# A home for every gate/up weight tile, plain fp32 down products, and routing through PSUM

## The edit

Every gate/up tile has its own home: `up_hi` of 16 tiles, and 16 raw tiles in whose place the remainder is written. Transfers wait for no split; the order becomes up e, down e-5, a bias pair at every second step. Down products are plain fp32 for all experts, without their splits. The logits, the top indices and the one-hot table are read or written in PSUM; the subtraction moves into the exponential's bias and the division into the multiplication. On VectorE the work of an expert ends before the next one's begins.

```diff
 HIGH_AT, HIGH_TAIL = (2, 4, 6), 2
-BIAS_GROUP, BIAS_AFTER = 2, 4
-RAW = 4
-SPLIT = 10
+BIAS_GROUP, BIAS_LAG, BIAS_RING = 2, 4, 14
+UP_EARLY = 12
 DOWN_EARLY = 6
 ROOT_AT = 6
-UP_LEAD = 4
-DN_SPLIT, DN_RING, DN_AHEAD = 5, 6, 4
-UP_PAUSES = (2, 6)
+DOWN_LAG = 5
 LAG, LAG_FROM = 3, 8
...
         down_b = sb("down_b", [E, C])
-        w_up = [sb(f"w_up{i}", [P, CC, 2 * D]) for i in range(RAW)]
+        until_split = ctx.enter_context(ExitStack())
+        w_up = [sb(f"w_up{e}", [P, CC, 2 * D], F32, until_split) for e in range(UP_EARLY)]
+        until_split.close()
+        up_lo = [sb(f"up_lo{e}", [P, CC, 2 * D], F32R) for e in range(UP_EARLY)]
         w_dn = [sb(f"w_dn{i}", [P, CC, C]) for i in range(DOWN_EARLY)]
-        bias = sb("bias", [P, E, 2 * D])
-        up_hi = [sb(f"up_hi{i}", [P, CC, 2 * D], F32R) for i in range(SPLIT)]
-        up_lo = [sb(f"up_lo{i}", [P, CC, 2 * D], F32R) for i in range(SPLIT)]
+        bias = sb("bias", [P, BIAS_RING, 2 * D])
+        up_hi = [sb(f"up_hi{e}", [P, CC, 2 * D], F32R) for e in range(E)]
         warm = sb("warm", [P, 512], BF16)
...
         zT_lo = sb("zT_lo", [P, CC, P], F32R)
-        logits = sb("logits", [P, E])
         top_val = sb("top_val", [P, 8])
-        top_idx = sb("top_idx", [P, 8], U32)
-        top_idx_f = sb("top_idx_f", [P, TOPK])
-        top_rel = sb("top_rel", [P, TOPK])
+        top_neg = sb("top_neg", [P, 1])
         top_exp = sb("top_exp", [P, TOPK])
...
         top_inv = sb("top_inv", [P, 1])
-        top_w = sb("top_w", [P, TOPK])
-        top_hot = sb("top_hot", [P, TOPK, E])
         top_hot_w = sb("top_hot_w", [P, TOPK, E])
...
         hid_t = [sb(f"hid_t{i}", [P, CC, P]) for i in range(2)]
-        hid_hi = [sb(f"hid_hi{i}", [P, CC, P], F32R) for i in range(2)]
-        hid_lo = [sb(f"hid_lo{i}", [P, CC, P], F32R) for i in range(2)]
-        dn_hi = [sb(f"dn_hi{i}", [P, CC, C], F32R) for i in range(DN_RING)]
-        dn_lo = [sb(f"dn_lo{i}", [P, CC, C], F32R) for i in range(DN_RING)]
         y_stats = sb("y_stats", [P, 6])
...
         y_out = sb("y_out", [P, C])
+        until_split = ctx.enter_context(ExitStack())
+        w_up += [sb(f"w_up{e}", [P, CC, 2 * D], F32, until_split) for e in range(UP_EARLY, E)]
+        until_split.close()
+        up_lo += [sb(f"up_lo{e}", [P, CC, 2 * D], F32R) for e in range(UP_EARLY, E)]
...
         b_acc = bank[4]
+        top_idx = bank[5][:, 0:8].bitcast(U32)
+        top_hot = bank[5][:, 8:8 + TOPK * E].rearrange("p (r e) -> p r e", r=TOPK)
...
             def load_up(e):
-                sp.dma_start(w_up[e % RAW][:, :, :], a["w_up"][e].rearrange("p (c n) -> p c n", c=CC)).then_inc(up_in[e], 16)
+                sp.dma_start(w_up[e][:, :, :], a["w_up"][e].rearrange("p (c n) -> p c n", c=CC)).then_inc(up_in[e], 16)
...
                 rows = slice(g * BIAS_GROUP, (g + 1) * BIAS_GROUP)
-                sp.dma_start(bias[:, rows, :], a["gu_b"][:, rows, :].broadcast_to([P, BIAS_GROUP, 2 * D])).then_inc(bias_in[g], 16)
+                first = g * BIAS_GROUP % BIAS_RING
+                if g * BIAS_GROUP >= BIAS_RING:
+                    sp.wait_ge(s["up_biased"], (g + 1) * BIAS_GROUP - BIAS_RING)
+                sp.dma_start(bias[:, first:first + BIAS_GROUP, :], a["gu_b"][:, rows, :].broadcast_to([P, BIAS_GROUP, 2 * D])).then_inc(bias_in[g], 16)
...
             sp.dma_start(down_b[:, :], a["down_b"]).then_inc(s["down_b_in"], 16)
-            for e in range(2, E):
-                if e >= RAW:
-
-                    sp.wait_ge(s["up_split"], e - RAW + 1)
-                load_up(e)
-                if e - 2 == DOWN_EARLY:
+            for e in range(2, E + DOWN_LAG):
+                if e == UP_EARLY:
+
+                    sp.wait_ge(s["proj_done"], 1)
+                if e < E:
+                    load_up(e)
+                d = e - DOWN_LAG
+                if d == DOWN_EARLY:
                     sp.wait_ge(s["s_done"], SCORE_TILES)
-                load_down(e - 2)
-                if 0 <= e - BIAS_AFTER < E // BIAS_GROUP:
-                    load_bias(e - BIAS_AFTER)
-            load_down(E - 2)
-            load_down(E - 1)
+                if d >= 0:
+                    load_down(d)
+                g = e - BIAS_LAG
+                if g >= 0 and g % BIAS_GROUP == 0 and g < E:
+                    load_bias(g // BIAS_GROUP)
             sp.wait_ge(s["y_out_ready"], 1)
...
                     pe.wait_ge(s["hid_t_ready"], e - 1)
-                if e - 2 >= DN_SPLIT:
-                    pe.wait_ge(s["hid_lo_ready"], e - 1 - DN_SPLIT)
                 for c in range(CC):
...
                 pe.wait_ge(s["hid_t_ready"], e + 1)
-                k = e % 2
-                if e < DN_SPLIT:
-                    pe.wait_ge(dn_in[e], 16)
-                    terms = ((hid_t[k], w_dn[e]),)
-                else:
-                    pe.wait_ge(s["dn_split"], e - DN_SPLIT + 1)
-                    hi, lo = dn_hi[e % DN_RING], dn_lo[e % DN_RING]
-                    terms = ((hid_hi[k], hi), (hid_hi[k], lo), (hid_lo[k], hi))
-                for i, (h, w) in enumerate(terms):
-                    if i == 2:
-                        pe.wait_ge(s["hid_lo_ready"], e - DN_SPLIT + 1)
-                    for c in range(CC):
-                        m = pe.matmul(b_acc[:, 0:C], h[:, c, :], w[:, c, :], start=e == 0 and c == 0,
-                                      stop=e == E - 1 and i == 2 and c == CC - 1)
+                pe.wait_ge(dn_in[e], 16)
+                for c in range(CC):
+                    m = pe.matmul(b_acc[:, 0:C], hid_t[e % 2][:, c, :], w_dn[e][:, c, :], start=e == 0 and c == 0,
+                                  stop=e == E - 1 and c == CC - 1)
                 m.then_inc(s["down_done"], 1)
...
                 act.wait_ge(up_in[e], 16)
-                if e >= SPLIT:
-                    act.wait_ge(s["gu_done"], e - SPLIT + 1)
-                act.activation(up_hi[e % SPLIT][:, :, :], w_up[e % RAW][:, :, :], ACT.Copy).then_inc(s["up_hi_ready"], 1)
+                act.activation(up_hi[e][:, :, :], w_up[e][:, :, :], ACT.Copy).then_inc(s["up_hi_ready"], 1)
...
                 early += 1
-            act.wait_ge(s["logits_done"], 1)
-            act.activation(logits[:, :], b_logits[:, 0:E], ACT.Copy).then_inc(s["logits_ready"], 1)
-            act.wait_ge(s["top_rel_ready"], 1)
-            act.activation(top_exp[:, :], top_rel[:, :], ACT.Exp).then_inc(s["top_exp_ready"], 1)
+            act.wait_ge(s["top_val_ready"], 1)
+            act.wait_ge(s["top_neg_ready"], 1)
+            act.activation(top_exp[:, :], top_val[:, 0:TOPK], ACT.Exp, bias=top_neg[:, :]).then_inc(s["top_exp_ready"], 1)
...
                     act.wait_ge(s["down_done"], e - 1)
-                to = (hid_t if e < DN_SPLIT else hid_hi)[e % 2]
-                act.activation(to[:, :, :], b_ht[e % 2][:, 0:C].rearrange("p (c n) -> p c n", c=CC), ACT.Copy).then_inc(s["hid_t_ready"], 1)
-
-            def down_high(e):
-                act.wait_ge(dn_in[e], 16)
-                if e - DN_RING >= DN_SPLIT:
-
-                    act.wait_ge(s["down_done"], e - DN_RING + 1)
-                elif e == DN_SPLIT:
-
-                    act.wait_ge(s["proj_done"], 1)
-                act.activation(dn_hi[e % DN_RING][:, :, :], w_dn[e][:, :, :], ACT.Copy).then_inc(s["dn_hi_ready"], 1)
+                act.activation(hid_t[e % 2][:, :, :], b_ht[e % 2][:, 0:C].rearrange("p (c n) -> p c n", c=CC), ACT.Copy).then_inc(s["hid_t_ready"], 1)
...
                     glu(e)
-                up = e + ahead - sum(p < e for p in UP_PAUSES)
-                if up < E and e not in UP_PAUSES:
-                    up_high(up)
-                if DN_SPLIT <= e + DN_AHEAD < E:
-                    down_high(e + DN_AHEAD)
+                if e + ahead < E:
+                    up_high(e + ahead)
...
-            dve.wait_ge(s["logits_ready"], 1)
-            dve.max(top_val[:, :], logits[:, :]).then_inc(s["top_val_ready"], 1)
+            dve.wait_ge(s["logits_done"], 1)
+            dve.max(top_val[:, :], b_logits[:, 0:E]).then_inc(s["top_val_ready"], 1)
+            dve.tensor_reduce(top_neg[:, :], b_logits[:, 0:E], AX.X, ALU.max, negate=True).then_inc(s["top_neg_ready"], 1)
             dve.wait_ge(s["top_val_ready"], 1)
-            dve.tensor_tensor(top_rel[:, :], top_val[:, 0:TOPK], top_val[:, 0:1].broadcast_to([P, TOPK]), ALU.subtract
-                              ).then_inc(s["top_rel_ready"], 1)
-            dve.max_index(top_idx[:, :], top_val[:, :], logits[:, :]).then_inc(s["top_idx_ready"], 1)
+            dve.max_index(top_idx, top_val[:, :], b_logits[:, 0:E]).then_inc(s["top_idx_ready"], 1)
             add_bias(0)
             dve.wait_ge(s["top_idx_ready"], 1)
-            dve.tensor_copy(top_idx_f[:, :], top_idx[:, 0:TOPK]).then_inc(s["top_idx_f_ready"], 1)
+            dve.wait_ge(s["experts_ready"], 1)
+            dve.tensor_tensor(top_hot, expert_no[:, :].rearrange("p (o e) -> p o e", o=1).broadcast_to([P, TOPK, E]),
```

(69 more changed lines are left out.)

## The computation

```python
# x: 128 tokens x 256 of a core; E = 16 experts, D = 256, TOP_K = 4, all fp32
logits = x @ router_weight.T + router_bias
top_val, top_idx = jax.lax.top_k(logits, TOP_K)
top_val = jax.nn.softmax(top_val, axis=-1)
router_scores = zeros_like(logits).at[arange(T)[:, None], top_idx].set(top_val)
gate_up = einsum('th,ehd->etd', x, gate_up_proj) + gate_up_proj_bias[:, None, :]
gate, up = minimum(gate_up[..., ::2], 7.0), clip(gate_up[..., 1::2], -7.0, 7.0)
glu = gate * sigmoid(gate * 1.702)
out = einsum('etd,edh->eth', (up + 1.0) * glu, down_proj) + down_proj_bias[:, None, :]
out = (out * router_scores.T[:, :, None]).sum(axis=0)
y = layernorm(x + out)
```

## Baseline

| | before |
|---|---|
| time, median of 3 (lowest to highest) | 89.58 us (89.26 to 98.6) |
| profiled execution: its time, span of the slowest core | 89.45 us, 87.3 us |
| spans of the 8 cores | 84.9 to 87.3 us |
| busy PE, DVE, ACT, POOL | 73.1, 57.7, 46.2, 56.5 us |
| granted clock 30 to 40, 40 to 50, 50 to 60, 60 to 80 us | 0.94, 0.74, 0.92, 1.00 |
| DMA share 30 to 40, 40 to 50, 50 to 60, 60 to 70 us | 1.03, 1.00, 0.84, 0.28 |
| POOL up_lo x16, dn_lo x11: busy, mean | 38.0 us, 2378 ns; 14.1 us, 1289 ns |
| ACT up_hi x15, dn_hi x11: busy, mean | 16.2 us, 1082 ns; 6.9 us, 624 ns |
| DVE mean per expert: two bias adds, two bounds, hid | 428, 422, 414, 414, 474 ns |
| ACT gelu per expert, mean | 380 ns |

### One profiled run, no edit

One profiled execution on the slowest core, in us unless ns is written; L12 is line 12 of the kernel. 1 busy time (PEld: TensorE's weight loads), 2 busy tenths in 40 slices (PEclk: granted clock), 3 DMA queues, 4 the chain that ended last, 5 costly groups with the idle time before them and its releaser, 6 DMA issues.

```text
span 87.3 us, 1364 instructions; the slowest of 8 cores (84.9 to 87.3 us)
## 1 busy us (share of the span) xinstructions
PE 73.1 (84%) x395; PEld 57.6 (66%) x397; DVE 57.7 (66%) x148; ACT 46.2 (53%) x106; POOL 56.5 (65%) x47
## 2 busy tenths in 40 slices
PE   4965699999999996999008999999999999999900
PEld 1352536999998553886006778888998988887800
DVE  4346666977954124104999978777789999999440
ACT  2401869999960131404393938899594444343200
POOL 6003898097799019485519299999999999950030
PEclk9999957999998589999975569999999999999996
DMA  1978999989999999999999997797800000000001
GB/s 12 208 210 274 279 285 327 366 240 248 335 297 284 360 353 262 319 369 329 284 294 316 360 343 262 275 155 251 312 8 0 0 0 11 0 0 0 0 0 60
DMA packets 7208, 18.09 MB, mean 207 GB/s; under 512 B 1042, under 2 KB 1954, under 8 KB 7202
## 3 DMA queue, kind: packets, MB, share of 16 engines
q1 hardware_dynamic: 6914, 17.80, 66.1%
q10 hardware_dynamic: 288, 0.22, 1.1%
HBM read 17.88 MB, written 0.13 MB: 206 GB/s over the span
## 4 chain that ended last, share of the span: by engine, by line
PE 45%; DMA 21%; ACT 12%; DVE 8%; issue 6%; POOL 3%; POOLq 1%; SPq 0%; DVEq 0%
PE bank L389 20%; DMA w_up<-in_w_up 15%; PE bank L426 15%; ACT probs L502 8%; DMA w_q<-in_w_q 6%; PE bank L409 5%; ACT up_hi L461 3%; POOL up_lo L802 3%; PE bank L339 1%; PE bank L315 1%; DVE bank L682 1%; DVE neg_max L622 1%; PE bank L449 1%; PE bank L447 1%; ACT parts L475 1%
## 5 line engine op out<-in xcount | busy, mean ns | idle before, releaser
L802 POOL TENSOR_TENSOR up_lo<-w_up,up_hi 128x1024 fp32r<-128x1024 f32 x16 | 38.0, 2378 | 9.5 <-ACT up_hi L461 9.2
L461 ACT ACTIVATE up_hi<-w_up 128x1024 fp32r<-128x1024 f32 x15 | 16.2, 1082 | 8.5 <-DMA w_up<-in_w_up 8.4
L819 POOL TENSOR_TENSOR dn_lo<-w_dn,dn_hi 128x512 fp32r<-128x512 f32 x11 | 14.1, 1289 | 1.8 <-ACT dn_hi L552 1.8
L389 PE MATMUL bank<-up_hi,zT_hi 128*128 128x512 f32 x32 | 11.6, 446 | 0.3 <-ACT zT_hi L516 0.3
L389 PE MATMUL bank<-up_hi,zT_lo 128*128 128x512 f32 x32 | 10.5, 411 | 0.0
L389 PE MATMUL bank<-up_lo,zT_hi 128*128 128x512 f32 x32 | 10.4, 407 | 0.0
L502 ACT ACTIVATE probs<-bank,neg_max 128x128 f32<-128x128 f32 x32 | 9.1, 478 | 0.8 <-DVE neg_max L622 0.8
L552 ACT ACTIVATE dn_hi<-w_dn 128x512 fp32r<-128x512 f32 x11 | 6.9, 624 | 4.5 <-PE bank L426 4.4
L304 PE MATMUL bank<-warm 128*128 128x512 bf16 x23 | 8.1, 484 | 1.2 <-DVE warm L577 1.2
L746 DVE SCALAR_TENSOR_TENSOR hid<-up,scores,bank 128x256 f32<-128x256 f32 x16 | 7.6, 474 | 1.8 <-ACT bank L534 1.8
L282 PEld LDWEIGHTS bank<-v_one,probs_t 128*128 128x128 f32 x64 | 8.2, 192 | 0.3
(11 more groups left out here) (114 smaller groups left out, 126.1 us busy)
## 6 DMA issues: line engine op xcount, KB each, us to landing
w_up<-in_w_up SPq DMA_DIRECT2D x16, 512.0 KB, 9.7
w_dn<-in_w_dn SPq DMA_DIRECT2D x16, 256.0 KB, 10.6
bias<-in_gu_b SPq DMA_DIRECT2D x8, 512.0 KB, 12.4
w_q<-in_w_q SPq DMA_DIRECT2D x1, 256.0 KB, 4.9
w_o<-in_w_o SPq DMA_DIRECT2D x1, 256.0 KB, 9.3
xT<-in_x_t SPq DMA_DIRECT2D x1, 192.0 KB, 3.1
kv_tab<-in_kv_tab ACTq DMA_DIRECT2D x1, 152.5 KB, 3.3
x_own<-in_x_own SPq DMA_DIRECT2D x1, 128.0 KB, 9.5
```

What stands on the lines that cost most here:

```text
L389: m = pe.matmul(b[:, :], zt[:, c, :], w[k][:, c, :], start=i == 0 and c == 0, stop=i == 2 and c == CC - 1)
L461: act.activation(up_hi[e % SPLIT][:, :, :], w_up[e % RAW][:, :, :], ACT.Copy).then_inc(s["up_hi_ready"], 1)
L802: pool.tensor_tensor(up_lo[e % SPLIT][:, :, :], w_up[e % RAW][:, :, :], up_hi[e % SPLIT][:, :, :].bitcast(F32), ALU.subtract).then_inc(s[" ...
L819: pool.tensor_tensor(dn_lo[e % DN_RING][:, :, :], w_dn[e][:, :, :], dn_hi[e % DN_RING][:, :, :].bitcast(F32), ALU.subtract).then_inc(s["dn ...
```

## On the chip

Slower: a run takes 1.3% more time than it did.

| | before | after |
|---|---|---|
| time, median of 22 runs (lowest) | 89.0 us (87.95) | 90.8 us (89.17) |
| ratio after to before, 95% interval | | 1.013 [1.008, 1.018] |
| profiled execution: its time, span | 89.45 us, 87.3 us | 91.46 us, 89.7 us |
| spans of the 8 cores | 84.9 to 87.3 us | 84.2 to 89.7 us |
| busy PE, DVE, ACT, POOL, slowest core | 73.1, 57.7, 46.2, 56.5 us | 73.9, 52.0, 40.9, 42.8 us |

The kernel became 1.3% slower, where 84.3 us was forecast. Between the slowest cores of the two profiles GpSimd lost 13.7 us of work and ScalarE 5.3 us, and the time did not fall.

The account below looks back on a forecast made before the run. Once z is known, TensorE was taken to stand still for the routing and then to set the pace. The terms -4.5 - 2.05 + 1.5 = -5.0 us gave 84.3 us, between 82.3 and 86.6.

Parts of the forecast that it names:

- The routing ends early and TensorE no longer stands for it: Routing after z: with logits read from PSUM at once, it should end before gate/up 3 does, at about 41.2 us.
- That removes 4.5 us of standing and 2.05 us of slow work from the time: TensorE: 4.5 us of standing for the scores and 1.2 + 0.85 us of slow gate/up and down work go.
- The change brings weights earlier: Weight transfers: named as one part of what the change does, with no size of its own.
- The work taken off GpSimd and ScalarE is worth nothing by then: Splitting saved on GpSimd (14.1 us) and ScalarE (6.9 us) lies off the chain by then.
- Plain fp32 down products cost 1.5 us: TensorE: plain down products take 0.86 us per expert where split ones take 0.72, 11 x 0.14 = 1.5 us more.
- VectorE's loop takes 2.4 us per expert, just under TensorE's 2.47: VectorE loses 11 subtractions but each hid waits for its own gelu: 2.4 us per expert against TensorE's 2.47.
- The strongest way to no gain: up_hi copies delay gelus, VectorE's loop takes 2.9 us per expert, another routing operation held 2.1 us: 89.5 us or more.

## Afterwards

### Why the prediction was wrong

**Main cause.** In the changed kernel ScalarE asks for each raw gate/up tile nine experts ahead, without the pauses after the gelus of experts 2 and 6 that it had before, and it works through its list in order. On core 2, the slowest, the copy of the last tile (`up_hi` of expert 15) waits until 57.1 us for its weights, the copies of `hid` that the down products need stand behind it, and TensorE stands for 4.4 us and then loses 2.9 us in a stretch with a granted clock of 0.50 to 0.70. Moving the last three copies back in the list, and nothing else, brought the kernel from 89.97 us to 86.05 us (one run); leaving 3.5 MB of bias transfers out, so that the weights land in time, brought it to 86.3 us.

**The routing ends early and TensorE no longer stands for it: right.** On core 0 the scores were ready at 39.7 us instead of 45.8, and TensorE went from the gate/up product of expert 3 straight into expert 4.

**That removes 4.5 us of standing and 2.05 us of slow work from the time: this step failed.** The same routing alone in the kernel before changed nothing, ratio 1.0005 [0.996, 1.005], though the wait for the scores fell to 1.0 us at most. The step took the end of one wait on core 0 for a gain at the end. I read the rows of core 0, the slowest; on cores 1, 4 and 7 of the kernel before, the chain ran over a second wait for weights, up to about 54 us, which the faster routing hardly moved: with it alone the copy of that tile started at 52.8 to 54.6 us instead of 53.5 to 55.0, and waited for its weights on all eight cores instead of five. Being early there means waiting longer there. On core 0 of the changed kernel the step did come in part, a span of 84.2 us instead of 87.3, less two new waits of 0.69 and 1.22 us for copies of `hid`; but the time is that of the slowest core, and that was now core 2 with 89.7 us.

**The change brings weights earlier: true, but not where it counted.** It was taken as a help without asking when each tile is needed by the list that copies it. The last raw tile is asked for after expert 6's gelu, at 53.7 us on core 2, and landed at 57.1. The queue moved about 300 GB/s up to then, as it did before the change.

**The work taken off GpSimd and ScalarE is worth nothing by then: nothing speaks against it,** and no run shows it alone; busy GpSimd fell from 56.5 to 42.8 us on the slowest cores with the time up.

**Plain fp32 down products cost 1.5 us: right in TensorE's own time.** An expert takes TensorE 2.47 us in the steady stretch (0.22 + 1.39 + 0.86) where it took 2.33, eleven times.

**VectorE's loop takes 2.4 us per expert, just under TensorE's 2.47: right in size, wrong in weight.** It measured 2.39 us. But one group of down products for two experts comes between experts 8 and 9, and TensorE needs `hid` of experts 4 and 5 there at once. With the three copies moved back, TensorE still stood on the slowest core for 0.70 us at the down product of expert 1 and 0.23 and 0.28 us around that group, and the end of the chain ran over the last `hid`. With VectorE's overlap put back as well none of these waits was left on the slowest core, and the kernel went from 86.05 to 84.50 us; put back alone, the overlap did nothing (90.37 us).

**The strongest way to no gain** was said to be `up_hi` copies that delay the gelus, so that VectorE's loop takes 2.9 us per expert, and a second small routing operation held for 2.1 us. The loop ran at 2.39 us wherever the copies had their weights, and no routing operation was held. The culprit was the right copy, but the price lay in its wait for weights and in the copy of `hid` behind it, not in the loop's pace.

The forecast 84.3 us is close to what the kernel takes with both holds taken away, 84.50 us, and this is partly chance: beside a kernel before of 88.7 us that is a gain of 4.2 us, not 5.0, and of another kernel. The sum had no term for a wait that starts only because the work before it is faster.

### What to carry to other kernels

Before a freed wait is counted, look on every core, not only the slowest, for the next wait in the chain and ask whether it moves with the work or stands nearly at a fixed time, as the landing of the weights did here. In an in-order list, place each preparation of later work by the later of two times, that of its data and that of its need, not as far ahead as buffers permit. An overlap that is worth nothing by itself can be worth some 1.6 us, as here, once the wait that hid it is gone; such edits have to be tried together too.

### What the runs showed of the hardware

On core 0 of the kernel before, the small subtract on VectorE, 128x4 with both inputs in SBUF, took 2.14 us while a GpSimd subtract was running, and ended with it (40.36 + 2.36 = 42.72 against 40.60 + 2.14 = 42.74 us). In the changed kernel on core 0, with GpSimd busy from 35.9 to 43.1 us without a break, the sum of four exponentials and the reciprocal, each with one input in SBUF, took 0.15 us each. The Trainium skill, page "SBUF — State Buffer", section "SBUF: two separate sides", says that a VectorE operation with two SBUF inputs and a GpSimd operation that reads SBUF exclude each other for a whole instruction. The two traces agree with that.

TensorE's clock fell after the standing. On core 2 of the changed kernel, after 4.4 us of standing (2.1 us busy of 6.0) the granted clock was 0.50 for 58 to 62 us and 0.70 for 62 to 66 us. On core 0 of the same kernel, whose wait at that place was 1.22 us, it stayed at 1.00 from 40 to 80 us.
